# Mixture of experts: tokens gathered by index lists instead of scattered to slots, expert outputs accumulated in two rows per token, shared down-projection after the experts

## What was changed

The rows of `x` are stored once, in token order, in a table `xtab` with a row of zeros ahead; weights and output numbers of each token follow as `words`. The router makes, with one-hot operands and 16 matmuls, a list of token numbers for each expert (`idx`). POOL gathers an expert's 128 rows by that list, in place of SP's load from `xbuf`; the 32 scatters to `xbuf` and its zeroing go. In POOL's loop the gather for expert e+2 stands ahead of the scatter of expert e-2. `ybuf` has two rows per token, by the parity of the rank, and the scatter adds to what is there; a scatter waits for the one two before it. The shared down-projection (8 tiles of 12 matmuls) moves behind the experts, where DVE adds it and then the two rows, tile by tile. The shared products get four buffers, and the ring's spare buffers are placed elsewhere.

```diff
@@ SP
+            rows = xtab[1:N + 1, :].rearrange("(t p) d -> p t d", p=P)
+            for h in range(2):
+                t = slice(h * T // 2, (h + 1) * T // 2)
+                sp.wait_ge(norm.normed, (h + 1) * T // 2)
+                sp.dma_start(rows[:, t, 0:D], x3[:, t, :]).then_inc(rows_stored, 16)
...
+            sp.wait_ge(routed, 2)
+            sp.dma_start(rows[:, :, D:DX], words[:, :, :]).then_inc(rows_stored, 16)
+            sp.wait_ge(table, 2)
...
-            sp.wait_ge(scattered, 16 * T * K)
-            for e in range(2):
-                sp.dma_start(xe[:, e, :], xbuf[e * CAP:(e + 1) * CAP, :]).then_inc(xe_loaded[e], 16)
...
-                if not (last and q >= RING - 2):
-                    sp.wait_ge(xe_used, e + 1)
-                    sp.dma_start(xe[:, q % 2, :], xbuf[bass.ds((e + 2) * CAP, CAP), :]
-                                 ).then_inc(xe_loaded[q % 2], 16)
...
-            yr = ybuf.rearrange("(t r p) d -> r p t d", r=K, p=P)
+            yr = ybuf.rearrange("(t p r) d -> p t r d", r=PAR, p=P)
+            for r in range(PAR):
                 for q in range(4):
...
+                for h in range(2):
+                    t = slice(h * T // 2, (h + 1) * T // 2)
+                    sp.dma_start(yb[:, t, r, :], yr[:, t, r, :]).then_inc(ew_loaded[2 * r + h], 16)
@@ POOL
-            for t in range(T):
-                for k in range(K):
-                    pool.indirect_dma_start(xbuf, bass.IndirectOffsetOnAxis(ap=scat[:, t, k:k + 1], axis=0),
-                                            x3[:, t, :], None, bounds_check=E * CAP - 1,
-                                            oob_is_err=False).then_inc(scattered, 16)
...
+            def gather(e):
+                pool.indirect_dma_start(xe[:, e % 2, :], None, xtab, bass.IndirectOffsetOnAxis(ap=idx[:, e:e + 1], axis=0),
+                                        bounds_check=N, oob_is_err=False).then_inc(xe_loaded[e % 2], 16)
+
+            def scatter(e):
                 pool.wait_ge(y_ready, e + 1)
+                if e >= 2:
+                    pool.wait_ge(y_stored[(e - 2) % 4], 16 * ((e - 2) // 4 + 1))
                 pool.indirect_dma_start(ybuf, bass.IndirectOffsetOnAxis(ap=ne[:, e % RING:e % RING + 1], axis=0),
-                                        y[:, e % 4, :], None, bounds_check=NOWHERE - 1,
-                                        oob_is_err=False).then_inc(y_stored[e % 4], 16)
+                                        y[:, e % 4, :], None, bounds_check=NOWHERE - 1, oob_is_err=False,
+                                        compute_op=ALU.add).then_inc(y_stored[e % 4], 16)
...
+            for e in range(E + 2):
+                if e + 2 < E:
+                    pool.wait_ge(xe_used, e + 1)
+                    gather(e + 2)
+                if e >= 2:
+                    scatter(e - 2)
@@ DVE, the index lists
+            then(dve.tensor_scalar(high[:, :, :], PS, -(LO - 1) / 2, ROUND, ALU.add, ALU.add))
+            then(dve.scalar_tensor_tensor(out=low5[:, :, :], in0=high[:, :, :], scalar=ROUND, in1=PS, op0=ALU.subtract,
+                                          op1=ALU.subtract))
+            for h in range(HI):
+                st.done(dve.scalar_tensor_tensor(out=hi_hot[:, :, h, :], in0=high[:, :, :], scalar=ROUND + LO * h,
+                                                 in1=val[:, :, :], op0=ALU.is_equal, op1=ALU.mult))
+            st.wait()
+            for v in range(LO):
+                ins = dve.tensor_scalar(lo_hot[:, v, :, :], low5[:, :, :], -float(v), None, ALU.is_equal)
...
+            for i in range(2):
+                dve.wait_ge(table, i + 1)
+                then(dve.tensor_tensor(picked, TB[i], own[:, :].unsqueeze(1).to_broadcast([P, LOH, E]), ALU.mult))
+                then(dve.tensor_reduce(tab[:, i * LOH:(i + 1) * LOH], picked, AX.X, ALU.add))
+            for h in range(HI):
+                r = slice(LO * h, LO * h + LO)
+                st.done(dve.transpose(slot_tok[r, :], tab[r, :]))
             st.wait()
+            dve.tensor_copy(idx[:, :], slot_tok[:, :]).then_inc(routed, 1)
@@ DVE, the end
+            for t in range(T):
+                down_added(t)
+                if t >= 3:
+                    combine(t - 3)
+            for t in range(T - 3, T):
+                combine(t)
@@ PE
+            for i in range(2):
+                pe.wait_ge(hot_ready, i + 1)
+                for t in range(T):
+                    ins = pe.matmul(TB[i], hi_hot[:, t, :, :], lo_hot[:, i * LOH:(i + 1) * LOH, t, :],
+                                    start=(t == 0), stop=(t == T - 1))
+                ins.then_inc(table, 1)
+            for m in range(2):
+                for n in (6, 7):
+                    gate_up(m, n)
...
-            for t in range(T - 1):
-                down(t)
-            for e in range(2):
-                turn_x(e, 16)
-            down(T - 1)
+            pe.wait_ge(s_silu, 2 * CC - 1)
+            turn_x(0, 16)
+            pe.wait_ge(s_silu, 2 * CC)
+            turn_x(1, 16)
+            pe.wait_ge(s_up, 2 * CC)
...
             expert_down(E - 1, 1, RING - 1, True)
+            for t in range(T):
+                down(t)
```

More of the change, by code:

```diff
@@ L58 @@
 WT, TO = D, D + E
-NOWHERE = N * K
+LO = 32
+HI = CAP // LO
+ROUND = 1.5 * 2.0 ** 23 * LO
+PAR = 2
+NOWHERE = N * PAR
 class Steps:
@@ L992, in group @@
                         split_low(pool, c, "su")
+                        split_low(pool, c, "sd")
             dq_qk.multiply(pool, 2, 0, 2)
@@ L1082, in _ @@
             group(G - 1, False, True)
+            split_high(act, c, "sd")
             n3.root(act, 0)
@@ L1319, in stage_c @@
     LAST = E // RING - 1
-    HW = CC * F
+    LOH = LO // 2
+    BEFORE_ROWS = 5
     with ExitStack() as ctx:
@@ L1326, in sem, with chunks @@
             return ctx.enter_context(nc.semaphore(n))
+        def chunks(ap, n):
+            return ap.rearrange("p (c n) -> p c n", c=n)
         x3 = g["x3"]
         c3, w = g["c"], g["c"]["w"]
-        w["sd"] = tuple(sb(f"sd_{s}", [P, CC, D], F16)[:, :, :] for s in ("hi", "lo"))
+        free = g["stage"][:, :, :].rearrange("p s n -> p (s n)")
         gb = sb("gb", [P, E])
@@ L1333, in stage_c @@
         ones = sb("ones16", [P, P], F16)
-        e256i, e256 = sb("e256i", [P, E], I32), sb("e256", [P, E])
+        y = sb("y", [P, 4, D])
+        spare = y[:, :, :].rearrange("p b n -> p (b n)")
+        biased = spare[:, 0:T * E].rearrange("p (t e) -> p t e", t=T)
+        m8 = spare[:, 256:256 + T * EG * 8].rearrange("p (t k) -> p t k", k=8)
+        tmp = spare[:, 512:512 + T * (E + PAD)].rearrange("p (t e) -> p t e", t=T)
+        esel = spare[:, 832:832 + T * (E + PAD)].rearrange("p (t e) -> p t e", t=T)
+        count = spare[:, 1152:1152 + 2 * T * (E // 2 + E)].rearrange("p (b t e) -> p b t e", b=2, t=T)
         score = sb("score", [P, T, E])
-        biased = sb("biased", [P, T, E])
-        m8 = sb("m8", [P, T * EG, 8])
         gs = sb("gs", [P, T, EG + PAD])
@@ L1347, in stage_c @@
         wt = sb("wt", [P, T, E])
+        par = sb("par", [P, T, E])
         wsum = sb("wsum", [P, T])
-        pos = sb("pos", [P, T, E])
-        key = sb("key", [P, T, E])
-        k8 = sb("k8", [P, T, 8])
         numi = sb("numi", [P, T], I32)
         num = sb("num", [P, T])
[L1356 to L1360, removed]
+        toki = sb("toki", [P, T], I32)
+        tok = sb("tok", [P, T])
+        words = sb("words", [P, T, 2 * E])
+        val = sb("val", [P, T, E], F16)
+        low5 = sb("low5", [P, T, E], F16)
+        high = sb("high", [P, T, E])
+        hi_hot = sb("hi_hot", [P, T, HI, E], F16)
+        lo_hot = free[:, 4096:8192].bitcast(F16).rearrange("p (l t e) -> p l t e", l=LO, t=T)
+        own = sb("own", [P, E])
+        tab = sb("tab", [P, LO])
+        slot_tok = sb("slot_tok", [P, E])
+        idx = sb("idx", [P, E], I32)
         xe = sb("xe", [P, 2, DX])
         xeT = sb("xeT", [P, 2, 2, CC, P], F16)
-        y = sb("y", [P, 4, D])
-        yb = g["w13"][:, :, :, :].rearrange("p s c n -> p (s c n)").rearrange("p (b t n) -> p b t n", b=2, t=T)
+        ssil, sup = ([sb(n, [P, D])[:, :]] + [free[:, (i + 2 * j) * D:(i + 2 * j + 1) * D] for j in range(3)]
+                     for i, n in enumerate(("ssil", "sup")))
+        sh = sb("sh", [P, D])
+        sT = tuple(sb(f"sT_{s}", [P, CC, N], F16) for s in ("hi", "lo"))
         hT = sb("hT", [P, 2, FC, P])
@@ L1394, in stage_c @@
         chosen_ready = sem("chosen_ready")
+        routed = sem("routed")
+        rows_stored = sem("rows_stored")
         pos_done = sem("pos_done")
-        idx_ready = sem("idx_ready")
-        scattered = sem("scattered")
+        hot_ready = sem("hot_ready")
+        table = sem("table")
         sg_proj = sem("sg_proj")
@@ L1425, in stage_c, with down_bank, shared_half @@
         PS = pb[7][:, 0:T * E].rearrange("p (t e) -> p t e", e=E)
-        def shared_half(eng, j, half, first):
-            n = j * 2 + half
```

(220 more changed lines are left out.)

64 lines of the change are left out of this document (26 added, 38 removed).

## The program it belongs to

```python
topk_idx, topk_w = _gate(x, gate_w, gate_bias)      # 4 of 32 experts per token
...
keep = pos < CAP                                    # CAP = 128 rows per expert
slot = jnp.where(keep, pos, CAP)
buf = jnp.zeros((E, CAP, H)).at[flat_e, slot].set(x_rep, mode='drop')
h = silu(einsum('ech,ehf->ecf', buf, w1)) * einsum('ech,ehf->ecf', buf, w3)
ob = einsum('ecf,efh->ech', h, w2)
y = where(keep[:, None], ob[flat_e, slot], 0)
out = (y.reshape(n, K, H) * topk_w[:, :, None]).sum(1)
shared = silu(x @ shared_gate) * (x @ shared_up) @ shared_down
return out + shared                                 # plus the residual
```

## Baseline

| | before |
|---|---|
| median of 3 runs | 1197.91 us (1197.71 to 1198.1) |
| profiled execution: time, span | 1195.34 us, 1193.6 us |
| PE busy | 1097.3 us (92%) |
| DVE busy | 747.2 us (63%) |
| ACT busy | 567.2 us (48%) |
| POOL busy | 397.6 us (33%) |
| mean granted TensorE clock | 0.976 |
| DMA | 154.80 MB, mean 130 GB/s |

### Profiler output for the unedited kernel

The page is one execution under the profiler, slowest core; times in us unless marked ns, Lnnn a source line. Parts: engine busy times, 40 slices in busy tenths (PEclk is TensorE's granted clock), DMA queues, the critical chain, the costliest instruction groups (busy, mean ns, idle before and its releaser), DMA issues. The chain is left out here.

```text
span 1193.6 us, 21817 instructions
## 1 busy us (share of the span) xinstructions
PE 1097.3 (92%) x8124; PEld 614.7 (51%) x8124; DVE 747.2 (63%) x1312; ACT 567.2 (48%) x823; POOL 397.6 (33%) x347
## 2 busy tenths in 40 slices
PE   6799999999999999889899999989997994999990
PEld 3345555555555555445444544544553443777770
DVE  5745767777777777845734742763566841777766
ACT  6655565555565564225413621531451431666660
POOL 2002333333333336344802810840530472111220
PEclk9999999999999999999999999999998996999995
DMA  8000111111111141059951980760011035999938
GB/s 319 1 18 23 48 35 42 46 35 53 35 35 53 35 132 44 1 149 268 313 137 40 281 262 1 250 183 0 1 37 54 8 129 207 333 377 408 362 110 325
DMA packets 48771, 154.80 MB, mean 130 GB/s; under 512 B 9227, under 2 KB 9483, under 8 KB 41552
## 3 DMA queue, kind: packets, MB, share of 16 engines
q1 hardware_dynamic: 43600, 149.35, 36.8%
q0 software_dynamic: 5120, 4.76, 1.2%
HBM read 129.41 MB, written 37.75 MB: 140 GB/s over the span
## 5 line engine op out<-in xcount | busy, mean ns | idle before, releaser
L85 PE MATMUL psum<-xT_hi,split 128*128 128x512 f16 x768 | 234.2, 381 | 10.8 <-PEq L839 4.8
L405 POOL TENSOR_TENSOR ksb<-fneg,ksb 128x512 f16<-128x512 f32 x64 | 74.0, 1157 | 281.0 <-ACT ksb L461 281.0
L85 PE MATMUL psum<-xT_lo,split 128*128 128x512 f16 x384 | 146.5, 382 | 0.0
L185 POOL TENSOR_TENSOR split<-stage,split 128x512 f16<-128x512 f32 x56 | 65.5, 1194 | 206.7 <-ACT split L227 187.7
L85 PEld LDWEIGHTS psum<-xT_hi,split 128*128 128x128 f16 (+1 forms) x768 | 75.4, 98 | 102.7 <-issue 12.0
L85 PE MATMUL psum<-Wk_hi,c_hi 128*128 128x512 f16 x256 | 98.5, 385 | 10.3 <-ACT Wk_hi L437 8.8
L85 PEld LDWEIGHTS psum<-xeT,split 128*128 128x128 f16 x1536 | 90.4, 99 | 17.4 <-issue 17.1
L85 PE MATMUL psum<-Wk_hi,c_lo 128*128 128x512 f16 x256 | 98.2, 383 | 0.0
L85 PE MATMUL psum<-Wv_hi,c_hi 128*128 128x512 f16 x256 | 97.0, 379 | 0.0
L85 PE MATMUL psum<-Wv_hi,c_lo 128*128 128x512 f16 x256 | 97.0, 379 | 0.0
L85 PE MATMUL psum<-Wk_lo,c_hi 128*128 128x512 f16 x256 | 96.4, 380 | 0.0
(11 more groups left out here) (251 smaller groups left out, 2345.7 us busy)
## 6 DMA issues: line engine op xcount, KB each, us to landing
craw<-in_ctx SPq DMA_DIRECT2D x32, 512.0 KB, 3.2
w_sb<-in_w SPq DMA_DIRECT2D x16, 1024.0 KB, 7.6
xbuf<-zero SPq DMA_DIRECT2D x8, 1152.0 KB, 8.0
xe<-xbuf SPq DMA_DIRECT2D x32, 288.0 KB, 6.7
stage<-in_qk_codes SPq DMA_DIRECT2D x16, 512.0 KB, 6.3
stage<-in_qk_scales SPq DMA_DIRECT2D x64, 128.0 KB, 7.4
w_sb<-in_w SPq DMA_DIRECT2D x16, 512.0 KB, 8.1
ybuf<-zero SPq DMA_DIRECT2D x8, 1024.0 KB, 10.1
```

What stands on the lines that cost most here:

```text
L85: ins = pe.matmul(out, lhs(a, c), rhs(b, c), start=(k == 0), stop=(k == len(passes) - 1))
L185: ins = eng.tensor_tensor(*(ap[:, i:min(i + PIECE, flat[0].shape[1])] for ap in flat), op)
L405: pool.tensor_tensor(ksb[:, par, 1, t, :], fneg[:, t, :], ksb[:, par, 0, t, :], ALU.subtract).then_inc(k_lo, 1)
```

## Forecast, written ahead of the run

The prediction took slot numbers, scatters and the first load to bound the front, and PE the experts. Its terms, -30 - 3 + 12 + 3 = -18 us, led from 1197.9 to about 1179 us, 8 times in 10 between 1164 and 1194.

## On the chip

The kernel now needs 1.5% more time.

The kernel became slower: 1216.49 us (median of 4 runs, 1212.12 to 1217.92) against 1197.81 us for the kernel before; the ratio is 1.0152, 95% interval 1.0132 to 1.0171. The predicted time was 1179 us with a range to 1194; 1215 us was named as the strongest way to the other side. One run of the last experiment, in a slower state of the chip, is left out of its median.

The account below looks back on a forecast made before the run.

Parts of the forecast that it names:

- the strongest way to the other side: In the loop: gathers and adding scatters land late (8 us), turns about 6.8 us, some 1215 us; chance of slower 0.10.
- The front, -30 us: Before the experts: scatters go, lists cost 11 us more DVE, first up-projection near 974 us instead of 1004: -30 us.
- The first turns, -3 us: First turns of the experts: they no longer wait for a 6.5 us row load, -3 us.
- The loop, +12 us: Expert loop: gather behind scatter, landing near 5.2 us, turns of 5.4 instead of 4.84 for some 22 experts: +12 us.
- Its rival: In the loop: landings of 8 us make every turn about 6.8 us, some 1215 us; chance of slower 0.10.
- The end, +3 us: After the last expert: eight down tiles on PE, adds and store replace four loads and adds, 31 us instead of 28.
- If the gathers land without a wait it is 1167: Case for the whole kernel: gathers in the experts cause no wait, time 1167 us instead of about 1179.

Follow-up runs that it names:

- the last experiment: Against the kernel after: scatters three turns behind, third gather ahead of the last two shared products, two buffers, plain scatters instead of adding; 1183.48 us, ratio 0.9899.

## Afterwards

### Why the prediction was wrong

The change moves the rows of the experts from loads that SP issues to gathers that POOL issues, and the prediction split the time into four terms. The kernel took 1216.49 us where 1179 was forecast, slower than the 1197.81 before by 1.5%, where 1.6% faster was forecast.

**The main cause of the outcome** is that PE waits for gathered rows in the experts: 42.4 us in 17 waits where the kernel before had 5.1 us, and matmuls at the half clock after such waits. It is shown by its removal: with POOL's scatters put one turn later, the third and fourth gathers ahead of two shared products, and four row buffers instead of two, the waits were 5.1 us, the experts took 161.5 us from the first up-projection (976.5) to the last matmul (1138.05) instead of 214.3, and the kernel 1168.22 us, 48 us less. By the ratios to the kernel before (1.0152 and 0.9769), which was 1195.86 us beside that run, it is 46. The waits have three sources.

(a) In POOL's program each gather stood behind a scatter that waits for an earlier expert's output. Moving the scatters one turn back alone gave 1189.07 us, 27 us of the 48.

(b) The first wait, 12.1 us, came from shared products that POOL did ahead of the third gather. With that gather alone moved the kernel took 1211.11 us, 5.4 less, which the intervals do not hold apart (ratios 1.0111 and 1.0152); PE waited 2.98 us for the third gather and then 7.36 for the fourth, which still stood behind shared products. Both moves gave 1187.01 us, 29.5 of the 48.

(c) Beside the denser weight stream of the kernel with both moves a gather took a median of 7.7 us to land, up to 9.2 on the chain, and started 2.7 us after the transposition that freed its buffer (1053.03 to 1055.73): 10.4 us, where two buffers cover two turns of 4.84 us, 9.7. In the kernel before SP issued a row load 1.95 us after the transposition (1036.04 to 1037.99) and it landed in 7.0: 9.0 us. Four buffers, with the fourth gather moved too, gave the other 19 us (16 by the ratios, 0.9903 to 0.9769). Of 15.0 us of waits that went with them, 11.1 were in the loop and 3.9 in the first turns.

**The front, -30 us: right.** Building the index lists was put at 11 us more than the slot numbers took, and the first up-projection at 974 us. The lists were ready at 962.3 us and the projection started at 972.4 instead of 1003.4: 31 us.

**The first turns, -3 us: wrong.** The wait for the first row load in the loop (4.8 us before) was taken as gone. It became 12.1 us, because the third gather came from POOL only at 980.0 us though its buffer was free at 972.5. Here the prediction did not look at what else POOL has to do in order: two shared products stood ahead of that gather, 3.4 and 4.0 us.

**The loop, +12 us: the right mechanism, mis-sized, and this is the step that failed.** The prediction said that a gather behind the scatter has 4.1 us before its rows are needed, against landings of 6.6 (a figure read from scatters), and then let the landing shrink to 5.2 us because longer turns thin the stream. The stream did thin, to 269 to 297 GB/s between 1000 and 1150 us from 338 and 389 in the first 100 us of the loop before, but the landing hardly shrank: a gather on the chain took mostly 5.6 to 7.9 us. The room was smaller too. The adding scatter took 1.58 us on POOL, not 0.97, and a gather started 6.4 us after the transposition two experts before it. With a landing of 6.4 to 6.9 us that makes 12.9 to 13.4 us for two turns, as from 1019.57 to 1032.44, 1045.82 and 1058.83: 6.5 us a turn and not 5.4.

Taking the relief away alone would not have given the outcome: with 6.6 us the prediction's own sum has 2.5 us of waiting in two turns, an estimated +27 us for its 22 experts and some 1194 us in all. Its rival came to 1215 us, near what was measured, in part by luck: it had landings of 8 us, which did not come, and it had no term for the first wait or for the clock.

The forecast leaves 172 us for the 32 experts (162.6 - 3 + 12), and they took 214.3. In PE's time the 43 us between are 10 more for the first wait (12.1 us, where 2 were left), 18 more in the loop's waits (30.3 us, where 12 were forecast), and 15 us of PE's work: outside all waits it took 171.9 us, against 156.4 for the same matmuls in the kernel with four buffers. That last part goes with the half clock (0.91 over the experts against 0.99, fp32 matmuls of 592 ns taking up to 1062), which was not in the sum at all. It is an account of where PE's time went. Where a late gather bounds the turn, slower work also shortens the wait, and no run shows what the clock alone costs.

**The end, +3 us: right.** Eight down tiles took 20.7 us on PE, and from PE's last expert to the end it was 29.5 us instead of 27.5: 2 us more.

**"If the gathers land without a wait it is 1167": about right**, 1168.22 us (1170 by the ratio to the kernel before) with all but 5.1 us of the waits taken out.

The Trainium skill, "DMA: Bandwidth & Descriptors", section "Anatomy of one DMA — SWDGE (gpsimd) path", gives 2.0 us plus the bytes at 436 GB/s for one DMA on POOL's path. By it the 288 KB of a gather would land in an estimated 2.7 us. The trace comes near it for the shortest gather on the chain, 3.60 us from issue of which 1.05 are POOL's own, and not for the rest, 4.4 to 7.9 us beside the weight stream and up to 9.2 with both moves. No run here has a gather with the DMA engines to itself.

Not settled: why a landing beside the stream takes what it takes. With both moves made, plain scatters in place of adding ones did not change the time (ratio 0.9899 to the kernel before, against 0.9903), and gathers still took 7.2 us instead of 7.7, so most of it is not the adding. A plain load of the rows in place of the gather was not tried in the new kernel. In the kernel before such loads landed in 7.0 us in the busiest part, so a gather is not known to be much slower than a load; what differed there was that SP issued it with nothing else to wait for.

### What to carry to other kernels

When a load moves to an engine that also issues something else, it inherits that engine's order: write down, for each turn, what the instruction ahead of it waits for, and put ahead only what is ready by then. Size a prefetch by the landing measured under the full stream, and do not let the forecast assume that waiting will shorten it; count two turns as issue delay plus landing, and add the clock that PE loses after each wait. If the landing is longer than the turns that the buffers cover, try more buffers: here two more took the loop's waits away at a higher DMA rate, and taking the adding out of the scatters did not.

### What the runs showed of the hardware

- DMA busy share is no measure of what is left. With two row buffers, the scatters one turn later and the third gather moved ahead, the DMA engines were 98 to 100% busy at 332 to 349 GB/s between 1000 and 1100 us; with four buffers they were 103% busy by the same count and moved 398 to 401 GB/s.
- With four buffers the weight loads took a median of 11.6 us to land (7.7 with two; the loads of 1024 KB to `w_sb`) while the gathers stayed at 7.6 (7.7): longer landings in SP's queue did not come with longer ones for POOL's gathers. The Trainium skill, "DMA: Bandwidth & Descriptors", section "Queues, rings and completion order", says that each DMA engine goes round its queues packet by packet; the two medians agree with that.
- An indirect scatter that adds cost POOL a median of 1584 ns, a plain one 1017, in otherwise equal kernels (971 in the kernel before).
- The same gather took 1.05 us on POOL when it stood behind a scatter and 1.5 us when it started at DVE's release of its buffer. No run here tells why.
